# Two half-width products side by side for the last 17 rows of an attention block

**Profile.** The page is one execution under the profiler, slowest core; times in us unless marked ns, Lnnn a source line. Parts: engine busy times, 40 slices in busy tenths (PEclk is TensorE's granted clock), DMA queues, the critical chain, the costliest instruction groups (busy, mean ns, idle before and its releaser), DMA issues.

```text
span 431.4 us, 9573 instructions
## 1 busy us (share of the span) xinstructions
PE 416.9 (97%) x3526; PEld 346.5 (80%) x3526; DVE 294.7 (68%) x860; ACT 249.0 (58%) x498; POOL 172.0 (40%) x258
## 2 busy tenths in 40 slices
PE   7986999999999999999999999999999999999996
PEld 6976999989999999855669597697777766667786
DVE  0556789889898888745888356576388777666553
ACT  1243544466555654679765747737466777666662
POOL 2345533345666466730255042242235433444100
PEclk9999899999999999999999899999999999999999
DMA  7998699868999965866675240330521233332111
GB/s 215 238 236 184 148 250 224 189 163 179 192 195 208 199 174 116 157 189 136 155 90 153 39 129 2 74 74 0 74 58 39 53 74 74 87 74 64 44 32 59
DMA packets 80145, 54.40 MB, mean 126 GB/s; under 512 B 64355, under 2 KB 70348, under 8 KB 80003
## 3 DMA queue, kind: packets, MB, share of 16 engines
q1 hardware_dynamic: 80099, 53.80, 55.6%
HBM read 30.66 MB, written 7.94 MB: 89 GB/s over the span
## 4 chain that ended last, share of the span: by engine, by line
PE 89%; DMA 3%; ACT 2%; issue 2%; SPq 2%; DVE 1%; POOL 0%; DVEq 0%; ACTq 0%
PE bank L541 21%; PE bank L765 8%; PE bank L767 8%; PE bank L766 8%; PE bank L741 5%; PE bank L743 5%; PE bank L742 5%; PE bank L744 5%; PE bank L745 5%; PE bank L599 3%; PE bank L602 3%; PE bank L823 2%; DMA xt<-v 2%; PE bank L601 2%; PE bank L806 2%
## 5 line engine op out<-in xcount | busy, mean ns | idle before, releaser
L1389 DVE SCALAR_TENSOR_TENSOR glo<-g,up,ghi 128x512 f16<-128x512 f32 (+2 forms) x108 | 82.3, 768 | 65.8 <-ACT ghi L955 65.7
L946 ACT ACTIVATE g<-bank,b_sb,down 128x512 f32<-128x512 f32 (+2 forms) x108 | 81.0, 753 | 45.7 <-PE bank L745 45.6
L765 PE MATMUL bank<-w2hi,ghi 128*128 128x192 f16 (+2 forms) x414 | 101.9, 246 | 0.0
L766 PE MATMUL bank<-w2lo,ghi 128*128 128x192 f16 (+2 forms) x414 | 101.8, 246 | 0.0
L767 PE MATMUL bank<-w2hi,glo 128*128 128x192 f16 (+2 forms) x414 | 101.8, 246 | 0.0
L955 ACT ACTIVATE ghi<-g,up 128x512 f16<-128x512 f32 (+2 forms) x108 | 75.0, 699 | 0.0
L541 PE MATMUL bank<-wtok_sb,xa_sb 128*128 128x192 f32 x384 | 69.3, 331 | 1.4 <-DMA xa_sb<-in_xa 1.4
L541 PEld LDWEIGHTS bank<-wtok_sb,xa_sb 128*128 128x128 f32 x384 | 61.9, 191 | 1.8 <-DMA xa_sb<-in_xa 1.7
L1093 POOL TENSOR_TENSOR v<-x,v 128x512 f16<-128x512 f32 (+2 forms) x18 | 20.6, 1143 | 91.7 <-ACT v L918 91.7
L1078 POOL TENSOR_TENSOR v<-x,v 128x384 f16<-128x384 f32 x32 | 29.2, 912 | 57.0 <-ACT v L891 57.0
L599 PE MATMUL bank<-v,pp 128*128 128x193 f16 x160 | 37.3, 249 | 6.2 <-issue 4.6
(11 more groups left out here) (186 smaller groups left out, 857.0 us busy)
## 6 DMA issues: line engine op xcount, KB each, us to landing
xa_sb<-in_xa SPq DMA_DIRECT2D x32, 384.0 KB, 3.6
xb_sb<-in_xb SPq DMA_DIRECT2D x16, 384.0 KB, 5.1
out_ab<-h SPq DMA_DIRECT2D x15, 384.0 KB
aout_sb<-in_aout SPq DMA_DIRECT2D x5, 576.0 KB, 4.9
h<-in_txtb SPq DMA_DIRECT2D x16, 90.0 KB, 4.1
xt<-v SPq DMA_TRANSPOSE x82, 3.7
ain_sb<-in_ain SPq DMA_DIRECT2D x2, 576.0 KB, 5.4
ain_sb<-in_ain SPq DMA_DIRECT2D x3, 288.0 KB, 3.3
```

What stands on the lines that cost most here:

```text
L765: eng.matmul(out, hi, w2hi[:, q, :], start=(q == 0), stop=False)
L766: eng.matmul(out, hi, w2lo[:, q, :], start=False, stop=False)
L946: eng.activation(g32[:, u % 4, 0:N], ps_f1[u % 4][:, 0:N], ACT.Gelu, bias=b1_sb[:, q:q + 1], scale=down[:, 0:1]).then_inc(gelu_done, 1)
L1389: eng.scalar_tensor_tensor(glo[:, s % 2, q, 0:N], g32[:, u % 4, 0:N], up[:, 3:4], ghi[:, s % 2, q, 0:N], ALU.mult, ALU.subtract).then_inc( ...
```

**Starting point.**

| what | before |
|---|---|
| time, median of 3 | 431.75 us (431.12 to 433.16) |
| the profiled execution: time, span | 433.18 us, 431.4 us |
| TensorE busy | 416.9 us, 97% of the span |
| VectorE busy | 294.7 us, 68% |
| ScalarE busy | 249.0 us, 58% |
| DMA traffic | 54.40 MB, mean 126 GB/s |
| share of the chain of waits that lies on TensorE | 89% |

**Task.**

```
h = patches @ W.T + b                         # 196 rows per image, inner size 768
h = concatenate([h, txt])                     # 273 rows
x = layernorm(h)
scores = x @ x.T / sqrt(192), causal          # 273 x 273
h = h + softmax(scores) @ x
y = layernorm(h)
h = h + concatenate([routed_ffn(y[:6]), gelu(y[6:] @ fc1.T + b1) @ fc2.T + b2])
```

**Patch.** The stationary operand of the rest takes 32 rows, so 64 columns. The product for the first key block is written to output partitions 0 to 63, the one for the second key block to partitions 64 to 127, and the two alternate. They are no longer accumulated onto each other: ScalarE copies 98 partitions instead of 34, two stores per image bring both parts to HBM, two times two loads bring them back, and the class stage adds four parts instead of two.

```diff
-QC = 64
+QC = 32
@@ build
-    attn_c = nc.dram_tensor("attn_c", [NC * PC, 2, D + 1], F32).ap()
+    attn_c = nc.dram_tensor("attn_c", [2, NC * PC, 2, D + 1], F32).ap()
-        ac = sb("ac", [RC, 2, D + 1], F32, actx)
+        ac = sb("ac", [QC * 2 + RC, 2, D + 1], F32, actx)
-        acp = sb("acp", [PC, NC, 2, D + 1], F32, bctx)
+        acp = sb("acp", [PC, NC, 2, 2, D + 1], F32, bctx)
@@ slot (SyncE)
-                    eng.dma_start(attn_c[i * MC:(i + 1) * MC].rearrange("p r d -> (p r) d"),
-                                  ac[:, i % 2, :]).then_inc(st_ac[i % 2], 16)
+                    for r in range(2):
+                        eng.dma_start(attn_c[r, i * MC:(i + 1) * MC].rearrange("p w d -> (p w) d"),
+                                      ac[2 * QC * r:2 * QC * r + RC, i % 2, :]).then_inc(st_ac[i % 2], 16)
@@ load_rows_c (SyncE)
-                eng.dma_start(acp[:, 0:NC - 1], attn_c[0:(NC - 1) * PC].rearrange("(c p) r d -> p c r d", p=PC)
-                              ).then_inc(ld_acp, 16)
-                eng.dma_start(acp[0:PCL, NC - 1], attn_c[(NC - 1) * PC:NB * MC]).then_inc(ld_acp, 16)
+                for r in range(2):
+                    eng.dma_start(acp[:, 0:NC - 1, r], attn_c[r, 0:(NC - 1) * PC].rearrange("(c p) w d -> p c w d", p=PC)
+                                  ).then_inc(ld_acp, 16)
+                    eng.dma_start(acp[0:PCL, NC - 1, r], attn_c[r, (NC - 1) * PC:NB * MC]).then_inc(ld_acp, 16)
@@ values (TensorE)
-                for r in range(2):
-                    at = r * (PCOL_B - 128) + 256
-                    mm = weighted(ps_oc[:, 0:D + 1], pp[:, pb, at:at + QC, :].rearrange("p q r -> p (q r)"), None,
-                                  v[:, b, r, :], r == 0, r == 1)
+                for part in range(2):
+                    for r in range(2):
+                        at = r * (PCOL_B - 128) + 256
+                        out = ps_oc[2 * QC * r:2 * QC * (r + 1), part:D + 1]
+                        row = v[:, b, r, LO:HI2] if part else v[:, b, r, ONE:HALF]
+                        mm = eng.matmul(out, pp[:, pb, at:at + QC, :].rearrange("p q w -> p (q w)"), row,
+                                        start=(part == 0), stop=(part == 1))
@@ keep_last_rows (ScalarE)
-                eng.copy(ac[:, b, :], ps_oc[0:RC, 0:D + 1]).then_inc(oc_kept, 1)
+                eng.copy(ac[:, b, :], ps_oc[0:2 * QC + RC, 0:D + 1]).then_inc(oc_kept, 1)
@@ sum_rows_c (VectorE)
-                for r in range(2):
+                for k in range(4):
                     for p, g in parts:
-                        eng.tensor_tensor(own_c[p, g, :], own_c[p, g, :], acp[p, g, r, :],
+                        eng.tensor_tensor(own_c[p, g, :], own_c[p, g, :], acp[p, g, k // 2, k % 2, :],
                                           ALU.add).then_inc(hc_sum, 1)
-                    eng.wait_ge(hc_sum, 2 * (r + 1))
+                    eng.wait_ge(hc_sum, 2 * (k + 1))
```

More of the change, by code:

```diff
@@ L487, in load_classes @@
                 for b in range(2):
-                    eng.wait_ge(st_ac[b], 16 * NB // 2)
+                    eng.wait_ge(st_ac[b], 32 * NB // 2)
                 for j in range(2):
@@ L871, in keep_last_rows @@
                 if after(n, 2):
-                    eng.wait_ge(st_ac[b], (n // 2) * 16)
-                eng.copy(ac[:, b, :], ps_oc[0:RC, 0:D + 1]).then_inc(oc_kept, 1)
+                    eng.wait_ge(st_ac[b], (n // 2) * 32)
+                eng.copy(ac[:, b, :], ps_oc[0:2 * QC + RC, 0:D + 1]).then_inc(oc_kept, 1)
                 if CC_SLOT < n <= CC_SLOT + NC:
@@ L1295, in sum_rows_c @@
             def sum_rows_c():
-                eng.wait_ge(ld_acp, 32)
+                eng.wait_ge(ld_acp, 64)
                 eng.wait_ge(cc_kept, NC)
                 parts = ((slice(0, PC), slice(0, NC - 1)), (slice(0, PCL), slice(NC - 1, NC)))
-                for r in range(2):
+                for k in range(4):
                     for p, g in parts:
-                        eng.tensor_tensor(own_c[p, g, :], own_c[p, g, :], acp[p, g, r, :],
+                        eng.tensor_tensor(own_c[p, g, :], own_c[p, g, :], acp[p, g, k // 2, k % 2, :],
                                           ALU.add).then_inc(hc_sum, 1)
-                    eng.wait_ge(hc_sum, 2 * (r + 1))
+                    eng.wait_ge(hc_sum, 2 * (k + 1))
                 eng.reciprocal(rden_c[:, :], own_c[:, :, 0]).then_inc(hc_sum, 1)
             def add_rows_c():
-                eng.wait_ge(hc_sum, 5)
+                eng.wait_ge(hc_sum, 9)
                 for g in range(NC):
```

**Outcome.** New time over old: 1.0137, so slower.

The changed kernel takes 437.52 us (437.06 to 439.28, four runs) against 431.74 us before (median of four runs): a ratio of 1.0137, 95% interval 1.0099 to 1.0174. It is slower.

What follows compares the result with a forecast made beforehand. TensorE was taken to bound the kernel while images are processed. Full overlap saves 0.165 us for each of 32 images, 5.3 us; some 70%, 3.7 us, off 431.75 gives 428 us, range 425.5 to 436.5.

Steps and rivals of the forecast that it cites:

- the likeliest case: Products for the last 17 rows: some 70% of full overlap's 5.3 us gained, 3.7 us, giving 428 us.
- TensorE sets the pace with one image every 5.08 us: While images are processed, TensorE is always busy (110 to 150 us) and the chain of waits runs through its products.
- the second product of each pair runs beside the first: Four products for the last 17 rows, 0.33 us per image: full overlap halves this, some 70% of that expected.
- The sum of 428 us: Whole kernel: 3.7 us gained by overlapping the last 17 rows' products over 32 images, leaving 428 us.
- a rival at 26%: Entering and leaving half width drains TensorE, up to 0.17 us each, two per image: about 437 us; chance 26%.
- the second store, the wider copy and the additions lie on other engines: Second store per image, copy of 98 partitions instead of 34, four additions instead of two: off TensorE's path.
- DMA is the limit to watch: Between 110 and 150 us, while images are processed, DMA's share is 1.00, so it might become the limit.

**Why the prediction was wrong.**

Forecast was a gain to 428 us, 431.75 being the time before; the kernel became slower, 437.52 us. The main cause is two costs that the likeliest case put at nothing, each measured alone. The half-width products lose more at entry and exit (0.22 us per image) than their overlap returns (0.16): 0.50%. The added stores and loads cost behind the images' slots, where TensorE waits longer for transposes and, in most profiles, has a lower clock: 0.81% with the products of the kernel before. Of this second cost the amount is shown; how it divides between waits and clock is not.

| kernel | ratio to the kernel before |
|---|---|
| changed products, without the second store, loads and additions | 1.0050 (1.0019 to 1.0082) |
| old products, with the second store alone | 1.0029 (0.9994 to 1.0063) |
| old products, with the second loads and additions alone | 1.0050 (1.0022 to 1.0077) |
| the whole change | 1.0137 (1.0099 to 1.0174); timed again 1.0114 (1.0059 to 1.0169) |

The three parts add up to 1.29%, between the two measurements of the whole.

**That TensorE sets the pace with one image every 5.08 us: right.** With the changed products alone the slot, the time of one image, was 5.14 us, and 21 slots took 112.73 us instead of 111.39. What a slot lost, 0.06 us, showed in the progress of the first stage: 1.34 us over these slots.

**That the second product of each pair runs beside the first, for some 70% of 0.165 us per image: the mechanism right, the size larger.** The two products of a pair started within 0.01 us of each other, and the two pairs ended 0.08 us apart, as two single products do in the kernel before. With 64 columns but both blocks on the same half the slot was 5.30 us; with the two halves 5.14. The overlap is worth 0.16 us per image, nearly all of it, although each product loads its own weights.

**That the likeliest case has no loss at entry and exit: here the TensorE side of the prediction failed.** The sum of 428 us held the overlap and no term for the change to half width, which was left to a rival at 26%. The argument against this rival was that a product with three stationary columns between full-width ones shows no step, though it may not change the mode, as the prediction said itself. The 64-column products do have one: from the last full-width product to the first of them 0.18 us pass instead of 0.08, and as much on the way out. With 64 columns and both blocks on the same half, so without overlap, the kernel took 436.84 us against 432.27. Split over two visits per image it took 441.51 us where the changed kernel took 436.61, and the first stage lost 0.21 us per additional visit. So one visit costs 0.22 us (0.10 in, 0.10 out, 0.03 at the first step), the overlap returns 0.16, and 0.06 remain as a loss: 32 times 0.06 is 2 us, as the 2.6 us of the products alone (434.86 against 432.27) bear out within their interval. The Trainium skill, TensorEngine Tiling (Array Packing), Key Properties, says that changing the tiling mode drains TensorE and that different tiles can execute in parallel. The trace agrees, with 0.18 instead of 0.08 us at each border and pairs that start together; whether TensorE empties fully at a border it does not show. Slower weight loads are not the cause: those of 64 columns took 0.11 us, those of 128 columns 0.10.

**The rival, a drain of up to 0.17 us at each border and about 437 us: the time met, for half the reason.** The loss at the borders was there, but it was sized at 0.17 us each and 0.17 us net per image, where 0.10 and 0.06 were measured; that is 2 us of the 5.8. That its time came out is luck, owed to the second cost. The stated range ended at 436.5 us, below this rival's own time.

**That the second store, the wider copy and the additions lie on other engines, off TensorE's path, and cost nothing: here the larger part was lost, by the ratios.** The sentence holds in the slots: with the traffic of the change and the old products, 21 slots took 111.39 us, to the hundredth those of the kernel before, although DMA's share was 1.07. It does not hold behind them, where TensorE waits for transposes. In four profiles with the second stores in place it waited 1.8 to 2.8 us for those at the end of the first stage, in five without them 0.9 to 1.3; only where the products were split over two visits did it not wait there, the second stores notwithstanding. The transposes for the feed-forward layer stand in the same queue as the added transfers. With the second stores the class rows (six per image, stored and loaded back for the routed layer) came back later (4.07 us between the two issues, 2.56 before), and the first transpose behind them with them. With the second loads the last of four load issues held SyncE's queue for 3.71 us, so that the next transpose was issued 5 us after the first short load instead of 0.8. What these two delays cost differs between executions: in the profile of the added transfers alone, the slowest of nine, TensorE waited 3.9 us for transposes in the feed-forward layer, in the two of the changed kernel 0 and 0.6 us, and in those of the second store alone and of the second loads alone not at all. Where it did not wait, the granted clock between 235 and 245 us was 0.66, where the kernel before had 0.83 twice; this cost 1.6 us in the class stage. The added transfers alone cost 0.81% (1.005 to 1.0112 as a ratio), 435.72 us against 431.62.

**That DMA is the limit to watch, with its share of 1.00 in the slots: the wrong place.** Between 110 and 150 us the share was 1.02 and 0.98 in two profiles of the changed kernel and 1.07 with the added transfers alone, and cost nothing there. The cost came behind, where TensorE needs a transpose that lands late.

**What to carry to other kernels.**

Column halves ran side by side here, but a visit to half width must save more than its entry and exit, here 0.2 us: two pairs of 192 to 193 columns returned 0.16 us, too little, and half width without the second half was pure loss (0.22 us per image). So gather the half-width products into few visits before asking for the overlap; at 0.08 us returned per pair three pairs would about break even, an estimate that no run tried. And when a change adds transfers, look not only at the stage where the DMA share is high but at the next points where TensorE waits for a transfer: here 1.8 to 2.8 us instead of 0.9 to 1.3 at the end of the first stage.

**What the runs showed of the hardware that was not expected.**

- A product with 64 stationary columns between products with 128 costs 0.10 us at each border even where it uses only the first half. A float32 product with three columns showed no such step (75.60 to 75.71 and straight on before, 75.84 to 75.95 in the changed kernel). What makes the difference was not tried.
- An issue of a load on SyncE's queue can last 3.71 us where the same line took 0.68 just before, and what stands behind it is issued later: a transpose 5.04 us after the first short load instead of 0.79. TensorE need not wait for it.
- In the class stage the clock fell from 2.4 to 1.2 GHz while TensorE was busy throughout: in the changed kernel during the class products (64 streamed columns, float32), in the kernel before with the first feed-forward products behind them, which took 0.43 us from 238.03 on. The chain of waits of the changed kernel, start, length, what:

```profile
237.74 0.22 PE bank L809 x2
...
238.28 0.43 PE bank L809 x2
```

The granted clock between 235 and 245 us was 0.66 in that profile, 0.83 in both profiles of the kernel before, and 1.00 with the changed products alone. At 0.66 it is 6.8 us at the lower level, and the products in them take 0.43 us instead of 0.22. From the first class visit to the second it was 17.8 us at a clock of 1.00, 19.4 at 0.83 and 21.1 at 0.66. The second profile of the changed kernel, with a wait of 0.6 us, had 0.85 and 20.2 us. In all six profiles with added transfers the stretch was longer than in the four without, but that is one or two executions of each kernel. What decides whether the clock falls stays open.
